# Experts stage: all first weights are asked for ahead of the second ones, and the router runs while they come

## The chip, the cores and the metric

One core of one Trainium2 chip runs the whole kernel in one launch. The metric is the device time of that launch in microseconds (us), the median of several runs.

## The reference

The kernel computes a two-layer decoder over `x` of 8 sequences x 256 rows x 256 features, as six stages one after the other: gated linear attention, cross attention, mixture of experts, rotary attention, memory attention and a routed feed-forward. Each stage adds its result to its input and normalises the rows. The change is in the third stage, whose reference is, cut to its core:

```python
logits = jnp.einsum('th,eh->te', x, gate_weight)             # 32 router columns
probs = jax.nn.softmax(logits, axis=-1)
top_val, top_idx = jax.lax.top_k(probs, 8)
top_val = top_val / jnp.sum(top_val, axis=-1, keepdims=True)
onehot = jax.nn.one_hot(merge_groups[top_idx], 8)
w_tg = jnp.einsum('tk,tkg->tg', top_val, onehot)             # a weight for each of 8 groups
gu = gate_up_proj[dominant_experts]                          # 8 x (192 x 256): "first weights"
dn = down_proj[dominant_experts]                             # 8 x (256 x 96): "second weights"
gate, up = jnp.split(jnp.einsum('th,goh->tgo', x, gu), 2, axis=-1)
y = jnp.einsum('tgi,ghi->tgh', jax.nn.silu(gate) * up, dn)
out = jnp.einsum('tg,tgh->th', w_tg, y)
x = _layernorm(x + out)
```

Which eight experts are used is known only when `dominant_experts` has been read.

## The kernel before

Each stage is a function that writes one program for each engine; a barrier of all engines stands between stages (`close`), so a stage starts when the one before it has stored its rows. In `experts_stage` (from line 1352) the work goes by sequence i = 0 to 7 and by half-sequence n = 0 to 15 (128 rows each, `st` = n mod 2).

**SyncE (SP)** issues every load. It loads the list of experts (`dom`), x of sequence 0, the router's weights `gw` and the merge list `mg`. Then, for each of the 8 experts, it reads the expert's number into a register (line 1407), issues the load of its first weights into `gu_in` (line 1408, 192 KB) and then one or two loads of its second weights into `dn_in` (line 1414, 12 in all, since 96 rows may cross a tile of 128 partitions). Behind these come x of sequences 1 and 2 (line 1399), then the weights of the next stage, rotary (`early.loads`, line 2201 on). All of the weights' loads count on one semaphore, `w_loaded`, and `W_ALL` is their total.

**TensorE (PE)** turns x of sequence 0 (`turn_x`, line 1454), waits for `W_ALL`, computes the router's logits (line 1464, 8 matmuls in float32), waits for `w_ready` 3, computes the first half of the hidden values (`hidden(0, 0)`, line 1477, 12 matmuls), then `selected(0)` and `weights(0)` (lines 1485 and 1491, which turn the chosen probabilities and sum them by group), then `hidden(0, 1)`. Its loop over n then goes `turn(n-1)`, `down_product(n-2)`, `turn_x(i+1)` for even n, `hidden(n+1, 0)`, logits or group weights of the next sequence, `hidden(n+1, 1)`. So `turn_x(1)` is the first step of the loop, at n = 0, and the second weights are first used by `down_product(0)` at n = 2.

**ScalarE (ACT)** copies the turned x out (lines 1553 and 1556), waits for `W_ALL`, rounds the first weights to float16 (line 1582, `gu_hi`, one instruction for each of two chunks of features), the second ones (line 1583, `dn_hi`), then takes the exponentials (line 1563), then the silu of both halves (line 1570).

**VectorE (DVE)** waits for `W_ALL` ahead of all its work. It makes the group table, the low part of x, the remainders `gu_lo` (line 1698, two instructions) and `dn_lo` (line 1701), and only then the maxima of the logits (line 1611), the choice of eight (lines 1619 to 1633), the copy of the turned choice (line 1635), the weights by group (line 1640) and the products (line 1651). Every matmul of weights takes three passes (high x high, high x low, low x high).

**GpSimd (POOL)** has little in this part; later in the stage it prepares rotary's weights together with ACT (`early.weigh`, `early.hi`, `early.lo`, lines 2256 to 2266), a piece for each n from n = 2 on.

Of the kernel before, what the change touches and what calls it, by code (L numbers as in the profile page):

```python
# [21 lines left out]
ALU = mybir.AluOpType  # L22
ACT = mybir.ActivationFunctionType
AX_X = mybir.AxisListType.X

P = 128
# [4 lines left out]
DC = D // P  # L31
# [10 lines left out]
def one(ap, i):  # L42

    return ap[bass.ds(i, 1)].squeeze(0)
# [494 lines left out]
class CrossEarly:  # L539

    WSCALE = 64.0
# [810 lines left out]
def experts_stage(k, x_in, x_out, early, gate_w, gate_up, down, merge, dominant):  # L1352
# [3 lines left out]
    E, I = down.shape[0], down.shape[1]  # L1356
    GR = dominant.shape[1]
    KT = GR * I // P
    PASSES = ((0, 0), (0, 1), (1, 0))
    WSCALE, ASCALE = 64.0, 8.0  # L1360
    NH = B * ST
    s = Stage(k, "experts", x_in, x_out)
# [5 lines left out]
    dom = s.sb("dom", [1, GR], I32)  # L1368
# [12 lines left out]
     selT_ps, selT_ready, w_ps, wt_ready, rts_made) = (s.sem(n) for n in (  # L1381
        "w_loaded", "dom_loaded", "const_ready", "w_hi", "w_ready", "lg_ps", "nmx_ready", "e_ready", "top_made",
        "left_made", "sel_made", "selT_ps", "selT_ready", "w_ps", "wt_ready", "rts_made"))
    bn_made, mv_made = s.sem("bn_made"), s.sem("mv_made")
    h_ps, silu_ready, a_made, t_ps, t_hi, t_lo, y_ps, xT_hi = (s.sem(n) for n in (
        "h_ps", "silu_ready", "a_made", "t_ps", "t_hi", "t_lo", "y_ps", "xT_hi"))
    TB, YB, MB = 4, 6, 7
    W2 = 2 * 2 * I
    HALF = GR // 2
    hid = ps[:, 0:4, 0:W2].rearrange("p b (g o) -> p b g o", g=2)  # L1390
    turned = ps[:, TB:TB + 2, :].rearrange("p b n -> p (b n)")[:, 0:KT * P]
    misc = ps[:, MB, :]
# [2 lines left out]
    with nc.Block() as block:  # L1395
        @block.sync
        def _(sp):
            def load(i):
                sp.dma_start(xin[i % 3][:], one(s.x_in, i)).then_inc(x_in_slot[i % 3], 16)

            sp.dma_start(dom[:], dominant).then_inc(dom_loaded, 16)
            load(0)
            sp.dma_start(gw[:], gate_w.rearrange("(c p) n -> p c n", p=P)).then_inc(w_loaded, 16)
            sp.dma_start(mg[:], merge).then_inc(w_loaded, 16)
            sp.wait_ge(dom_loaded, 16)
            for n in range(GR):
                x = sp.value_load(dom[0:1, n:n + 1], min_val=0, max_val=E - 1)
                sp.dma_start(gu_in[:, :, n * 2 * I:(n + 1) * 2 * I],
                             one(gate_up, x).rearrange("(c p) o -> p c o", p=P)).then_inc(w_loaded, 16)
                first, end = n * I, (n + 1) * I  # L1410
                while first < end:
                    t, p0 = divmod(first, P)
                    m = min(end - first, P - p0)
                    sp.dma_start(dn_in[p0:p0 + m, t, :], one(down, x)[first - n * I:first - n * I + m, :])\
                      .then_inc(w_loaded, 16)
                    first += m
            load(1)
            load(2)
            early.loads(sp)
            for i in range(B):  # L1420
                if i + 3 < B:
                    sp.wait_ge(s.z_made, i + 2)
                    load(i + 3)
                s.store_x(sp, i)
                if i == 2:
                    sp.wait_ge(s.xo_stored, 16 * 2)
                    early.load_x0(sp, s.x_out)
            early.all_loaded(sp)
            sp.wait_ge(s.xo_stored, 16 * (B + 1))

        pieces = sum((n * I + I - 1) // P - n * I // P + 1 for n in range(GR))
        W_ALL = 16 * (2 + GR + pieces)

        @block.gpsimd
        def _(pool):
# [11 lines left out]
        def _(pe):  # L1447
# [58 lines left out]
            def down_product(n):  # L1506
                i, st = divmod(n, ST)
                pe.wait_ge(t_lo, n + 1)
                if st == 0:
                    pe.wait_ge(s.z_made, i + 1)  # L1510
                for t in range(KT):
                    for lp, rp in PASSES:
                        last = pe.matmul(ps[:, YB, st * D:(st + 1) * D], aT[n % 2][lp][:, t, :], dn[rp][:, t, :],
                                         start=t + lp + rp == 0, stop=t == KT - 1 and lp == 1)
                last.then_inc(y_ps, 1)

            turn_x(0)
            pe.wait_ge(w_loaded, W_ALL)
            logits(0)
            pe.wait_ge(w_ready, 3)  # L1520
            hidden(0, 0)
            pe.wait_ge(const_ready, 2)
            selected(0)
            weights(0)
            hidden(0, 1)
            for n in range(NH):
                i, st = divmod(n, ST)
# [19 lines left out]
        @block.scalar  # L1547
        def _(act):
            def turned_x(i):
                act.wait_ge(s.xT_ps, i + 1)  # L1550
                if i >= 1:
                    act.wait_ge(lg_ps, i)
                act.copy(s.xT[:].rearrange("p c s -> p (c s)"), ps[:, TB, :]).then_inc(xT_hi, 1)
                if i >= 2:
                    act.wait_ge(h_ps, 4 * (i - 1))
                act.copy(xT_p[i % 2][0][:].rearrange("p c s -> p (c s)"), ps[:, TB, :]).then_inc(xT_hi, 1)

            def exps(i):
                act.wait_ge(nmx_ready, i + 1)
                if i >= 1:  # L1560
                    act.wait_ge(sel_made, i)
                for st in range(ST):
                    last = act.activation(e[:, st, :], LG[:, st * E:(st + 1) * E], ACT.Exp, bias=nmx[:, st:st + 1])
                last.then_inc(e_ready, 1)

            def silu(n, half):
                act.wait_ge(h_ps, 2 * n + half + 1)
                if n >= 2:
                    act.wait_ge(a_made, 2 * (n - 2) + half + 1)
                act.activation(g[n % 2][:, HALF * half:HALF * (half + 1), :].rearrange("p (b g) i -> p b g i", g=2),  # L1570
                               hid[:, 2 * half:2 * half + 2, :, 0:I], ACT.Silu, scale=1.0 / WSCALE).then_inc(silu_ready, 1)

            def turned_hi(n):
                act.wait_ge(t_ps, n + 1)
                if n >= 2:
                    act.wait_ge(y_ps, n - 1)
                act.copy(aT[n % 2][0][:].rearrange("p t s -> p (t s)"), turned).then_inc(t_hi, 1)

            turned_x(0)
            act.wait_ge(w_loaded, W_ALL)  # L1580
            for dc in range(DC):
                act.activation(gu[0][:, dc, :], gu_in[:, dc, :], ACT.Copy, scale=WSCALE).then_inc(w_hi, 1)
            act.activation(dn[0][:], dn_in[:], ACT.Copy, scale=WSCALE).then_inc(w_hi, 1)
            exps(0)
            silu(0, 0)
            silu(0, 1)
            for n in range(NH):
                i, st = divmod(n, ST)
                if n >= 1:
                    turned_hi(n - 1)  # L1590
                if st == 0 and i + 1 < B:
                    turned_x(i + 1)
                if n + 1 < NH:
                    if st == 0 and i + 1 < B:
                        exps(i + 1)
                    silu(n + 1, 0)
                    silu(n + 1, 1)
                if 0 <= n - 3 < len(early.order):
                    early.hi(act, n - 3)
            turned_hi(NH - 1)  # L1600

        @block.vector
        def _(dve):
# [82 lines left out]
                last.then_inc(s.xo_ready, 1)  # L1686

            s.credits(dve)
            dve.wait_ge(w_loaded, W_ALL)
            dve.wait_ge(const_ready, 1)  # L1690
            dve.tensor_copy(mgf[:], mg[:])
            dve.tensor_copy(gf[:], gi[:]).then_inc(s.own2, 1)
            dve.wait_ge(s.own2, 1)
            dve.tensor_scalar(group[:], gf[:], mgf[:], None, ALU.is_equal).then_inc(const_ready, 1)
            turned_x(0)
            for dc in range(DC):
                dve.wait_ge(w_hi, dc + 1)
                dve.scalar_tensor_tensor(gu[1][:, dc, :], gu_in[:, dc, :], WSCALE, gu[0][:, dc, :], ALU.mult,
                                         ALU.subtract).then_inc(w_ready, 1)
            dve.wait_ge(w_hi, 3)  # L1700
            dve.scalar_tensor_tensor(dn[1][:], dn_in[:], WSCALE, dn[0][:], ALU.mult, ALU.subtract).then_inc(w_ready, 1)
            maxima(0)
            select(0)
            selected(0)
            weigh(0)
            products(0, 0)
            products(0, 1)
            for n in range(NH):
                i, st = divmod(n, ST)
                if n >= 1:  # L1710
                    turned_lo(n - 1)
                if st == 0:
                    if i + 1 < B:
                        turned_x(i + 1)
                        maxima(i + 1)
                        select(i + 1)
                elif i + 1 < B:
                    selected(i + 1)
                if st == 1 and i >= 1:
                    residual(i - 1)  # L1720
                if st == 1 and i + 1 < B:
                    weigh(i + 1)
                if n + 1 < NH:
                    products(n + 1, 0)
                    products(n + 1, 1)
                if st == 1 and i >= 1:
                    statistics(i - 1)
                if st == 0 and i >= 2:
                    normalised(i - 2)
# [1467 lines left out]
```

## Time and profile before

| what | value |
|---|---|
| median of 3 runs | 3088.36 us (3087.08 to 3092.89) |
| time of the profiled execution | 3079.99 us |
| its span in the trace | 3078.2 us |
| mean granted TensorE clock | 0.973 |
| PE, DVE, ACT, POOL busy | 92%, 71%, 60%, 63% of the span |

The span is the stretch from the first to the last instruction that the profiler recorded; 1.8 us of the execution's time lie around it. All places in the trace are given in us from the start of the span. The experts stage begins at about 2028 with its first load, and ends with its last store, issued at 2198.69.

### The profile page before, as it was taken

To read this page: it belongs to the slowest core of one execution; us is meant where nothing else is said; L and a number is where in the kernel's file an instruction comes from. 1 tells how busy PE (TensorE), PEld (TensorE's weight loads), DVE (VectorE), ACT (ScalarE), POOL (GpSimd) and SP (SyncE) were. 2 spreads that over 40 slices of the span, in tenths; PEclk is the share of its full clock that TensorE was granted. 3 is DMA by queue.
4 is the path that set the end of the run, shared out by engine and by line. 5 is a ranking of instruction groups with operands and counts; after the bars stand their busy time and mean duration, and the time that the engine had idled before them with its cause. 6 is when DMAs were issued, how large, how long until landed. Compare 5 with 4: busy or idle time off the path is not lost. (4 is left out here: it accounts for less than half of the span.)

```text
span 3078.2 us, 64997 instructions
## 1 busy us (share of the span) xinstructions
PE 2829.1 (92%) x21844; PEld 1999.6 (65%) x21844; DVE 2193.1 (71%) x6543; ACT 1832.6 (60%) x4200; POOL 1932.1 (63%) x1844
## 2 busy tenths in 40 slices
PE   7889999999989999989989999959699999978889
PEld 6747757757757757757757757736467667765666
DVE  4567767767767767777767767736488888864656
ACT  6746646646646646646646645636377777765553
POOL 2358768768768767767767767713466666657831
PEclk9899999999999999999999999979899999998999
DMA  4017627627627627627527626540245444536600
GB/s 149 28 31 140 107 49 142 107 49 144 104 50 144 104 47 147 102 51 146 101 48 146 103 49 120 103 132 31 68 82 93 84 89 85 90 71 217 195 30 28
DMA packets 794888, 293.15 MB, mean 95 GB/s; under 512 B 720945, under 2 KB 768569, under 8 KB 794557
## 3 DMA queue, kind: packets, MB, share of 16 engines
q1 hardware_dynamic: 794558, 288.98, 46.4%
q8 instruction: 179, 2.93, 0.4%
q14 instruction: 151, 1.23, 0.1%
HBM read 100.13 MB, written 12.58 MB: 37 GB/s over the span
## 5 line engine op out<-in xcount | busy, mean ns | idle before, releaser
L1042 PE MATMUL ps<-cross_pT_sb,cross_v_sb 128*128 128x256 f16 (+1 forms) x4992 | 701.2, 273 | 4.0 <-DVE cross_pT_sb L1257 4.0
L1144 ACT ACTIVATE cross_sc_sb<-cross_sc_sb,cross_nmx_sb 128x1024 f32<-128x1024 f32 (+1 forms) x512 | 493.7, 964 | 201.3 <-DVE cross_nmx_sb L1282 199.1
L892 POOL TENSOR_TENSOR cross_stage_sb<-cross_sc_sb,cross_stage_sb 128x1024 f16<-128x1024 f32 x256 | 545.4, 2131 | 20.5
L1042 PEld LDWEIGHTS ps<-cross_pT_sb,cross_v_sb 128*128 128x128 f16 (+1 forms) x4992 | 471.8, 98 | 119.2 <-DVE cross_pT_sb L1257 5.1
L1277 DVE CUSTOM_DVE_ANT_0 cross_sc_sb<-ps,cross_mask_sb,cross_nm_sb 128x512 f32<-128x512 f32 (+1 forms) x768 | 451.7, 588 | 59.0 <-PE ps L1004 57.3
L890 POOL CAST cross_stage_sb<-cross_sc_sb 128x1024 f16<-128x1024 f32 x256 | 265.3, 1036 | 344.8 <-ACT cross_sc_sb L1144 344.1
L1257 DVE TENSOR_TENSOR cross_pT_sb<-ps,cross_pT_sb 128x512 f16<-128x512 f32 (+1 forms) x512 | 248.9, 486 | 159.6 <-ACT cross_pT_sb L1127 159.6
L1004 PE MATMUL ps<-cross_kT_lo_sb,cross_qT_hi_sb 128*128 128x512 f16 (+1 forms) x1024 | 343.2, 335 | 0.0
L1004 PE MATMUL ps<-cross_kT_hi_sb,cross_qT_lo_sb 128*128 128x512 f16 (+1 forms) x1024 | 342.1, 334 | 0.0
L1004 PE MATMUL ps<-cross_kT_hi_sb,cross_qT_hi_sb 128*128 128x512 f16 (+1 forms) x1024 | 341.2, 335 | 0.8 <-DVE cross_nm_sb L1277 0.8
L1127 ACT CAST cross_pT_sb<-ps 128x512 f16<-128x512 f32 (+1 forms) x512 | 212.2, 414 | 121.5 <-PE ps L1013 121.2
L2611 ACT ACTIVATE rotary_sc_sb<-rotary_sc_sb,rotary_nm_sb 128x128 f32<-128x128 f32 (+1 forms) x512 | 228.1, 449 | 40.0 <-DVE rotary_nm_sb L2680 38.3
L1013 PE MATMUL ps<-ident,cross_sc_sb 128*128 128x128 f32 (+1 forms) x1280 | 224.4, 273 | 10.2 <-DVE cross_v_sb L1249 8.7
L1013 PEld LDWEIGHTS ps<-ident,cross_sc_sb 128*128 128x128 f32 (+1 forms) x1280 | 160.3, 141 | 78.3 <-issue 20.4
L1277 DVE CUSTOM_DVE_ANT_0 cross_sc_sb<-ps,cross_mask_sb 128x512 f32<-128x512 f32 x256 | 176.8, 691 | 16.8 <-PE ps L1004 15.9
L2414 POOL TENSOR_TENSOR rotary_rot_sb<-rotary_byc_sb,rotary_bys_sb 128x512 f32<-128x512 f32 x80 | 101.5, 1270 | 132.5 <-DVE rotary_bys_sb L2670 132.5
L874 POOL TENSOR_TENSOR cross_rr_sb<-cross_rr_sb,neg_half 128x4 f32<-128x4 f32 x168 | 173.8, 1035 | 14.0
L2619 ACT ACTIVATE rotary_pT_hi_sb<-ps 128x384 f16<-128x384 f32 x256 | 123.0, 481 | 77.2 <-PE ps L2534 77.2
L2680 DVE CUSTOM_DVE_ANT_0 rotary_sc_sb<-ps,rotary_cm_sb 128x128 f32<-128x128 f32 (+1 forms) x512 | 159.9, 349 | 5.1 <-PE ps L2525 5.1
L2534 PE MATMUL ps<-ident,rotary_sc_sb 128*128 128x128 f32 x768 | 134.9, 285 | 30.2 <-ACT rotary_sc_sb L2611 27.5
L1004 PEld LDWEIGHTS ps<-cross_kT_hi_sb,cross_qT_lo_sb 128*128 128x128 f16 x1024 | 101.0, 99 | 91.9 <-issue 1.7
L2685 DVE SCALAR_TENSOR_TENSOR rotary_pT_lo_sb<-ps,rotary_pT_hi_sb 128x384 f16<-128x384 f32 x256 | 141.0, 551 | 21.1 <-ACT rotary_pT_hi_sb L2619 19.4
(428 smaller groups left out, 7351.9 us busy)
## 6 DMA issues: line engine op xcount, KB each, us to landing
cross_bq_sb<-x_bq SPq DMA_DIRECT2D x64, 256.0 KB, 3.8
memory_c_in_sb<-ctxT SPq DMA_DIRECT2D x8, 1601.0 KB, 7.2
cross_c_in_sb<-ctxT SPq DMA_DIRECT2D x24, 512.0 KB, 5.8
memory_v_in_sb<-ctx SPq DMA_DIRECT2D x8, 1536.0 KB
cross_mask_sb<-mask SPq DMA_DIRECT2D x45, 256.0 KB, 3.1
cross_pT_sb<-cross_stage_sb SPq DMA_TRANSPOSE x512, 3.2
cross_wq_in_sb<-x_wq SPq DMA_DIRECT2D x4, 512.0 KB, 8.8
cross_wo_in_sb<-x_wo SPq DMA_DIRECT2D x4, 512.0 KB, 9.7
```

Source lines behind the costliest of these rows:

```text
L874: pool.tensor_tensor(rr[0:m, x % 4, :], rr[0:m, x % 4, :], k.neg_half[0:m, 0:NKV], ALU.pow)\
L890: pool.tensor_copy(hi, p).then_inc(split_hi, 1)
L892: pool.tensor_tensor(lo, p, hi, ALU.subtract).then_inc(split_lo, 1)
L1004: last = pe.matmul(out[:, 0:w], qT[u % 2][q][:, (n % G) * P:(n % G + 1) * P], kT[kk][:, g, e0:e0 + w], start=q + kk == 0, stop=q == 1)
L1013: last = pe.transpose(t_bank(x)[0:rows[e], (e % G) * P:(e % G + 1) * P], sc[n % 3][:, e * P:e * P + rows[e]], ident[:])
L1042: last = pe.matmul(ps[:, OB[m % 2], 0:2 * P], v[vv][0:rows[e], e, g * HD:(g + 1) * HD], pT(m % 2, pp, e)[0:rows[e]].rearrange("p g s -> p ...
L1127: act.copy(pT_p[m % 2][0][0:r, G * j - DT:G * j - DT + ne, n % 2, :], t_bank(x)[0:r, 0:ne * P].rearrange("p (e s) -> p e s", e=ne)).then_i ...
L1144: act.activation(piece, piece, ACT.Exp, bias=nmx[:, n % 3:n % 3 + 1], scale=-1.0, accum_out=sums[:, n, part:part + 1]).then_inc(exp_done i ...
L1257: dve.tensor_tensor(lo, t_bank(x)[0:r, 0:ne * P].rearrange("p (e s) -> p e s", e=ne), hi, ALU.subtract)\
L1277: dve.tensor_tensor_reduce(sc[n % 3][:, e0:e0 + w], s_bank(x)[:, 0:w], mask[:, e0:e0 + w], -1.0, 3.0e38 if c == 0 else nm[:, n % 3, c - 1: ...
L2611: last = act.activation(part, part, ACT.Exp, bias=nm[:, m % 4, st:st + 1], scale=-1.0, accum_out=sums[:, n, st:st + 1])
L2680: dve.tensor_tensor_reduce(sc[m % 4][:, a:b], ps[:, SCB[m % 2], a:b], cm[:, a:b], -SCALE, 3.0e38, ALU.add, ALU.min, nm[:, m % 4, st:st + 1 ...
```

## The change

- SP first issues the eight loads of first weights, keeping the eight expert numbers in registers, and then the twelve loads of second weights. The first ones count on two semaphores, `gu_loaded[0]` for experts 0 to 3 and `gu_loaded[1]` for experts 4 to 7; the second ones on `dn_loaded`; `w_loaded` counts the router's two small loads alone (`W_SMALL`).
- `gu_hi` and `gu_lo` are made for each half of the experts (both feature chunks at once) in place of each feature chunk.
- PE, ACT and DVE do the router's work ahead of the first weights' splitting. `hidden(0, 0)` waits for `w_ready` 1, `hidden(0, 1)` for 2, and `down_product(0)` for 3. `dn_hi` stands behind the silu of both halves, `dn_lo` behind the products of both.

```diff
             sp.wait_ge(dom_loaded, 16)
+            which = []
             for n in range(GR):
-                x = sp.value_load(dom[0:1, n:n + 1], min_val=0, max_val=E - 1)
+                which.append(sp.value_load(dom[0:1, n:n + 1], min_val=0, max_val=E - 1))
                 sp.dma_start(gu_in[:, :, n * 2 * I:(n + 1) * 2 * I],
-                             one(gate_up, x).rearrange("(c p) o -> p c o", p=P)).then_inc(w_loaded, 16)
+                             one(gate_up, which[n]).rearrange("(c p) o -> p c o", p=P)).then_inc(gu_loaded[n // HALF], 16)
+            for n, x in enumerate(which):
                 first, end = n * I, (n + 1) * I
...
-                      .then_inc(w_loaded, 16)
+                      .then_inc(dn_loaded, 16)
...
-        W_ALL = 16 * (2 + GR + pieces)
+        W_SMALL, GU_HALF, DN_ALL = 16 * 2, 16 * HALF, 16 * pieces
...
                 pe.wait_ge(t_lo, n + 1)
+                if n == 0:
+                    pe.wait_ge(w_ready, 3)
...
             turn_x(0)
-            pe.wait_ge(w_loaded, W_ALL)
+            pe.wait_ge(w_loaded, W_SMALL)
             logits(0)
-            pe.wait_ge(w_ready, 3)
-            hidden(0, 0)
             pe.wait_ge(const_ready, 2)
             selected(0)
             weights(0)
+            pe.wait_ge(w_ready, 1)
+            hidden(0, 0)
+            pe.wait_ge(w_ready, 2)
             hidden(0, 1)
...
             turned_x(0)
-            act.wait_ge(w_loaded, W_ALL)
-            for dc in range(DC):
-                act.activation(gu[0][:, dc, :], gu_in[:, dc, :], ACT.Copy, scale=WSCALE).then_inc(w_hi, 1)
-            act.activation(dn[0][:], dn_in[:], ACT.Copy, scale=WSCALE).then_inc(w_hi, 1)
             exps(0)
+            for h, x in enumerate(halves):
+                act.wait_ge(gu_loaded[h], GU_HALF)
+                act.activation(gu[0][:, :, x], gu_in[:, :, x], ACT.Copy, scale=WSCALE).then_inc(w_hi, 1)
             silu(0, 0)
             silu(0, 1)
+            act.wait_ge(dn_loaded, DN_ALL)
+            act.activation(dn[0][:], dn_in[:], ACT.Copy, scale=WSCALE).then_inc(w_hi, 1)
...
-            dve.wait_ge(w_loaded, W_ALL)
+            dve.wait_ge(w_loaded, W_SMALL)
...
             turned_x(0)
-            for dc in range(DC):
-                dve.wait_ge(w_hi, dc + 1)
-                dve.scalar_tensor_tensor(gu[1][:, dc, :], gu_in[:, dc, :], WSCALE, gu[0][:, dc, :], ALU.mult,
-                                         ALU.subtract).then_inc(w_ready, 1)
-            dve.wait_ge(w_hi, 3)
-            dve.scalar_tensor_tensor(dn[1][:], dn_in[:], WSCALE, dn[0][:], ALU.mult, ALU.subtract).then_inc(w_ready, 1)
             maxima(0)
             select(0)
             selected(0)
             weigh(0)
+            for h, x in enumerate(halves):
+                dve.wait_ge(w_hi, h + 1)
+                dve.scalar_tensor_tensor(gu[1][:, :, x], gu_in[:, :, x], WSCALE, gu[0][:, :, x], ALU.mult,
+                                         ALU.subtract).then_inc(w_ready, 1)
             products(0, 0)
             products(0, 1)
+            dve.wait_ge(w_hi, 3)
+            dve.scalar_tensor_tensor(dn[1][:], dn_in[:], WSCALE, dn[0][:], ALU.mult, ALU.subtract).then_inc(w_ready, 1)
```

## Rows read from the trace of the kernel before

**Rows 1.** Waits from 2026 to 2066: total us, times, longest.

```profile
PE ps L1464 <- DMA experts_dn_in_sb<-e_dn: 16.1, 1, 16.1
PE ps L1477 <- DVE experts_dn_lo_sb L1701: 4.7, 1, 4.7
```

**Rows 2.** Windows: length, busy of PE, PEld, DVE, ACT, POOL, granted clock, DMA share, GB/s.

```profile
2055.00:2063.00 8.00, 7.50 (x41) 4.44 (x40) 3.52 (x21) 3.45 (x7) 0.00 (x0) 0.84 1.07 374
2071.00:2079.00 8.00, 7.99 (x62) 6.07 (x61) 3.78 (x11) 3.89 (x6) 0.00 (x0) 1.00 0.00 1
```

**Rows 3.** Timeline of SP's queue, 2030 to 2047: start, duration of issuing, line.

```profile
2030.65 0.40 SPq L1408 DMA_DIRECT2D experts_gu_in_sb<-e_gu  x1
...
2037.26 0.38 SPq L1408 DMA_DIRECT2D experts_gu_in_sb<-e_gu  x1
2037.82 0.34 SPq L1414 DMA_DIRECT2D experts_dn_in_sb<-e_dn  x1
2038.91 0.38 SPq L1408 DMA_DIRECT2D experts_gu_in_sb<-e_gu  x1
...
2045.88 0.33 SPq L1414 DMA_DIRECT2D experts_dn_in_sb<-e_dn  x1
2046.26 0.43 SPq L1399 DMA_DIRECT2D experts_xr_sb<-rows  x1
```

**Rows 4.** DMA issues from 2024 to 2060: KB, median us to landing.

```profile
rotary_wo_in_sb<-r_wo SPq DMA_DIRECT2D x4, 512.0 KB, 10.6
...
experts_xb_sb<-rows SPq DMA_DIRECT2D x1, 256.0 KB, 2.7
...
experts_xr_sb<-rows SPq DMA_DIRECT2D x1, 256.0 KB, 3.7
```

**Rows 5.** Timeline of PE, ACT and DVE, 2032 to 2062: start, us, instructions.

```profile
2032.62 0.59 ACT L1556 CAST experts_xT_hi_sb<-ps 128x512 f16<-128x512 f32 x1
...
2048.15 2.86 ACT L1582 ACTIVATE experts_gu_hi_sb<-experts_gu_in_sb 128x1536 f16<-128x1536 f32 x2 [14.93 <-DMA experts_dn_in_sb<-e_dn]
...
2048.17 1.92 PE L1464 MATMUL ps<-experts_gw_sb,experts_xT_sb 128*128 128x32 f32 x8 [16.06 <-DMA experts_dn_in_sb<-e_dn]
...
2049.66 3.43 DVE L1698 SCALAR_TENSOR_TENSOR experts_gu_lo_sb<-experts_gu_in_sb,experts_gu_hi_sb 128x1536 f16<-128x1536 f32 x2 [0.45 <-ACT experts_gu_hi_sb L1582]
2050.91 1.47 ACT L1583 ACTIVATE experts_dn_hi_sb<-experts_dn_in_sb 128x1536 f16<-128x1536 f32 x1
...
2053.01 1.75 DVE L1701 SCALAR_TENSOR_TENSOR experts_dn_lo_sb<-experts_dn_in_sb,experts_dn_hi_sb 128x1536 f16<-128x1536 f32 x1
2054.68 0.22 DVE L1611 TENSOR_REDUCE experts_nmx_sb<-ps 128x2 f32<-128x64 f32 x1
...
2054.81 0.50 PE L1477 MATMUL ps<-experts_gu_hi_sb,experts_xT_hi_sb 128*128 128x384 f16 x1 [4.73 <-DVE experts_dn_lo_sb L1701]
...
2056.54 0.17 DVE L1633 RECIPROCAL experts_rts_sb<-experts_tsum_sb 128x2 f32<-128x2 f32 x1
...
2057.64 0.33 PE L1477 MATMUL ps<-experts_gu_hi_sb,experts_xT_hi_sb 128*128 128x384 f16 x1
...
2058.54 0.41 DVE L1635 COPY experts_selT_sb<-ps 32x256 f32<-32x256 f32 x1 [1.84 <-PE ps L1485]
...
2059.66 0.17 DVE L1640 SCALAR_TENSOR_TENSOR experts_wt_sb<-ps,experts_rts_sb 128x16 f32<-128x16 f32 x1 [0.70 <-PE ps L1491]
...
2061.51 0.60 PE L1454 MATMUL ps<-ident,experts_xr_sb 128*128 128x128 f32 x4
```

**Rows 6.** Windows on both sides of a fall of the clock, cross attention.

```profile
446.50:449.93 3.43, 1.56 (x8) 0.56 (x7) 2.70 (x7) 2.16 (x7) 3.35 (x3) 1.00 0.38 70
449.93:453.34 3.41, 3.41 (x14) 1.90 (x13) 1.18 (x3) 1.28 (x2) 0.52 (x1) 0.50 0.68 126
```

**Rows 7.** Rotary's loads: issuing time in ns (least, median, most), first and last start.

```profile
L2201 SPq DMA_DIRECT2D rotary_wo_in_sb<-r_wo x4: 527/1916/2449, 2052.3 to 2057.9; - x4
```

**Rows 8.** Timeline of ACT: the first use of a weight of rotary.

```profile
2089.09 1.05 ACT L2256 ACTIVATE rotary_wk_hi_sb<-rotary_wk_in_sb 128x1024 f16<-128x1024 f32 x1
```

More of the change, by code:

```diff
@@ L1383, in experts_stage @@
         "left_made", "sel_made", "selT_ps", "selT_ready", "w_ps", "wt_ready", "rts_made"))
-    bn_made, mv_made = s.sem("bn_made"), s.sem("mv_made")
+    bn_made, mv_made, dn_loaded = s.sem("bn_made"), s.sem("mv_made"), s.sem("dn_loaded")
+    gu_loaded = [s.sem(f"gu_loaded{h}") for h in range(2)]
     h_ps, silu_ready, a_made, t_ps, t_hi, t_lo, y_ps, xT_hi = (s.sem(n) for n in (
@@ L1389, in experts_stage @@
     HALF = GR // 2
+    halves = [slice(HALF * 2 * I * h, HALF * 2 * I * (h + 1)) for h in range(2)]
     hid = ps[:, 0:4, 0:W2].rearrange("p b (g o) -> p b g o", g=2)
```

## The prediction

> **What bounds the kernel now.** The kernel is six stages behind barriers, so I went straight to the start of the third one and asked when TensorE begins to work without a pause. I read four views in this order: the waits, the windows, SP's timeline, and the timeline of the other engines.
>
> The waits show two stalls of PE [rows 1]. It stood 16.1 us before the first logits, until a load of second weights landed, and 4.7 us before the first hidden values, until DVE had split the second weights. Neither the logits nor the hidden values read those weights. From 2055 on PE is busy 7.50 of 8 us, and from 2071 7.99 of 8 [rows 2]: from there the stage runs at PE's pace, and a microsecond gained ahead of the loop is kept, one for one. So the question is how much earlier the loop starts. Its first step is the turning of x of sequence 1, at 2061.51 [rows 5].
>
> SP's timeline shows who makes the weights late [rows 3]. The twenty loads of weights are issued from 2030.65 to 2046.21, and the last, issued at 2045.88, lets the splitting start at 2048.15 [rows 5], 2.3 us later. SP's own issuing is the limit there, since the landing follows the last issue so closely. The load of x of sequence 1 is the next in that queue, at 2046.26 [rows 3].
>
> **The change, part by part.** *Order of loads.* A pair of one first and one second load takes 2038.91 - 2037.26 = 1.65 us. From the end of the second load's issue (2037.82 + 0.34 = 2038.16) to the next first load are 0.75 us, the reading of the expert's number; with 0.38 for its own issue a first load alone takes 1.13 us [rows 3]. The fourth is then issued at 2030.65 + 3 x 1.13 = 2034.0, the eighth at 2030.65 + 7 x 1.13 = 2038.6. For issue to landing I have 2.3 us (the last second weights, above) and 2.7 and 3.7 us (256 KB of x) [rows 4]; I take 2.5, nearest to 192 KB, so the halves land at 2036.5 and 2041.1, with 2036.3 to 2037.7 and 2040.9 to 2042.3 as ends. The number of SP's instructions is unchanged: the last second weights still land at about 2048.15, and x of sequence 1 is still issued at about 2046.26. Nothing behind it on SP's queue moves.
>
> *The router ahead.* Its small loads were issued before 2030 and should be there by 2032.7, when ACT has made its first copy of x (the second one starts at 2032.62) [rows 5]. The logits then take 1.92 us, to 2034.7. Maxima, exponentials and choice took 2056.54 - 2054.68 = 1.86 us, giving 2036.5; turning the choice, 0.6 us at the low clock (an estimate: twice a part of the 0.42 us between the last hidden product and the copy at 2058.54); copy to weights by group 2059.83 - 2058.54 = 1.29 us, say 1.4 at the low clock: 2038.5. In all this the engines were idle before, so it costs nothing, and it takes work out of the stretch after 2054. DVE is in order, so `gu_lo` is queued behind this chain, and PE waits for it.
>
> *Splitting by halves.* The instructions have the same 1536 elements, so 1.4 us each on ACT and 1.7 on DVE [rows 5]. Half 0: ACT 2036.5 to 2038.0, DVE, free at 2038.5, to 2040.2. `hidden(0, 0)` starts there in place of 2054.81. Half 1: ACT 2041.1 to 2042.5, DVE to 2044.3; `hidden(0, 1)` follows. Twelve matmuls take 3.8 us at the low clock (one each 0.32 us, from the starts between 2054.81 and 2057.64) and 2.0 at the high one. So PE is through with both halves between 2046.3 and 2048.2.
>
> *What is late next.* x of sequence 1. With the 3.7 us that the same load took [rows 4] it lands at 2046.26 + 3.7 = 2050.0, and all of PE's queue stands behind it, since its turning is the loop's first step. PE waits 1.8 to 3.7 us. The loop starts at 2050.0 in place of 2061.5: **11.5 us** earlier. The first weights are therefore not the last word: they could land up to 2 us later at no cost.
>
> For the landing, the Trainium skill (DMA: Bandwidth & Descriptors, Anatomy of one DMA) puts a fixed cost of about 2.0 us and bytes over 436 GB/s on a transfer of its GpSimd path, 2.6 us for 256 KB. By it, as an estimate, the loop would start at 2048.9 and the sum be 1.1 us better; the row of this very load says 3.7, and the sum keeps that.
>
> *The second weights.* `dn_hi` runs on ACT at 2048.2 to 2049.6 and `dn_lo` on DVE to 2051.4. Both then have to take x of sequence 1: ACT at 2050.6 at the earliest, DVE one microsecond later (two copies of 0.5 us each ahead of it). So they lie in the wait for x, at no cost; if the weights came 1 us later they would add 0 to 1 us. `down_product(0)`, two steps later, comes far behind.
>
> *The clock.* In the stretch before 449.93 PE was busy 1.56 of 3.43 us, and the clock, 1.00 until then, stood at 0.50 for the next 3.41 us [rows 6]. A pause of 1.8 to 3.7 us before the loop can do the same, or can meet a clock that has not yet risen. Before, the loop started at 1.00 (a hidden product at 2057.64 already takes 0.33 us). The ends are 0, and a full 3.41 us at half speed, 1.7 us; a second such stretch would double that. I take 1.2, nearer the loss, since the pause is as long as the one in the row.
>
> **Sum:** 11.5 - 1.2 = 10.3 us less. Of the profiled execution's 3079.99 us, 3069.7; from the median of the runs shown, which lies 8.4 us higher, 3088.36 - 10.3 = **3078**.
>
> **Rivals.** (a) The clock stays up over the pause: 11.5 us, 3077. For it: the pause may be only 1.8 us. (b) The router's chain or the splits end after 2050, by late small loads or a burst of eight first loads that lands slowly, or the clock stays low for two such stretches: 2 to 4 us given back, 3081. Against it stand the 1.8 to 3.7 us of slack. (c) Nothing gained: the gain is met later by something with a time of its own. The candidate is rotary's weights, whose loads stand where they did. The last large one is issued by 2057.9 + 2.4 and lands within about 10.6 us, at 2071 [rows 4, 7]; the first use is at 2089.09 [rows 8], 2078 after the change, and of the first-loaded one. They would have to be 7 us later to matter: 3088. (d) Slower: SP is held by full queues. Rotary's loads show this, up to 2449 ns for one issue [rows 7]. If the eight first loads back to back did it, each of the twenty issues would take up to 2.0 us more, 40 us in all, and x of sequence 1 would land up to 40 us late: 3088 + 28 = 3116. It decides from 11.5 / 20 = 0.6 us more for each issue. Against it: 192 KB in 1.13 us are 174 GB/s, while the DMA engines moved 374 GB/s in the window from 2055 [rows 2].
>
> **How the numbers follow.** Chances: the forecast 0.62, (a) 0.17, (b) 0.12, (c) 0.06, (d) 0.03. A measurement of this kernel can tell about 0.2%, 6.2 us, from no change; its three runs lie 5.8 us apart. The forecast's terms give a gain of 8.1 (clock lost twice) to 12.6 us (x lands 1 us sooner), and the medians' own scatter adds some 1.5 us: 3074 to 3083, which holds (a) and most of (b). Faster by over 0.2%: nearly all of forecast and (a), most of (b): 0.85. Within 0.2%: (c), the rest of (b): 0.11. Slower: (d) with scatter: 0.04.
>
> **What would show it.** The logits at 2032.7 (from the same stage start), `hidden(0, 0)` at 2040 to 2041, `hidden(0, 1)` at 2044 to 2045, and a wait of PE for the load of x of sequence 1 of 2 to 4 us, ending at 2050; all later marks about 10 us earlier. Wrong would be: the eight first issues wider apart than 1.13 us, PE waiting at `hidden(0, 1)` past 2050, or a stage end (last store issued at 2198.69 before) that has moved by less than the loop's start.

## The result, and the profile after

The changed kernel took 3078.64 us (median of 6 runs, 3073.68 to 3085.37) beside 3090.24 us of the kernel before (6 runs, 3087.08 to 3095.36): a ratio of 0.996, 95% interval 0.9944 to 0.9975. The forecast was 3078, 10.3 us less; the medians lie 11.6 us apart.

The two profiled spans differ by far less, 3078.2 and 3076.5 us, so they first have to be taken apart by stages. Two instructions on SP's timeline mark the stage: the issue of its first load, and the issue of the load of x with which the rotary stage begins. For the kernel before:

```profile
2027.88 0.30 SPq L1401 DMA_DIRECT2D experts_dom_sb<-e_dom  x1
...
2202.14 0.37 SPq L2361 DMA_DIRECT2D rotary_xb_sb<-rows  x1
```

and for the changed one, with the queue's work between them (these rows answer to [rows 3]; a row with x8 runs from the start of the first issue to the end of the last):

```profile
2035.06 0.30 SPq L1403 DMA_DIRECT2D experts_dom_sb<-e_dom  x1
...
2037.85 8.42 SPq L1411 DMA_DIRECT2D experts_gu_in_sb<-e_gu  x8
2046.45 6.84 SPq L1418 DMA_DIRECT2D experts_dn_in_sb<-e_dn  x12
2053.34 0.43 SPq L1401 DMA_DIRECT2D experts_xr_sb<-rows  x1
...
2196.76 0.37 SPq L2369 DMA_DIRECT2D rotary_xb_sb<-rows  x1
```

The stage took 2202.14 - 2027.88 = 174.26 us before and 161.70 after: **12.56 us less**. Ahead of it, in code that the diff doesn't touch, this execution was 2035.06 - 2027.88 = 7.18 us longer, and behind it (876.06 and 879.74 us to the end of the span) 3.68 us longer: -12.56 + 7.18 + 3.68 = -1.70. From here on, places in the stage are counted from the issue of its first load.

PE's waits in the changed kernel (columns as in [rows 1]), from 2036 to 2066:

```profile
PE ps L1481 <- DVE experts_gu_lo_sb L1710: 2.1, 1, 2.1
...
PE ps L1489 <- DVE experts_sel_sb L1635: 2.0, 1, 2.0
...
PE ps L1458 <- DMA experts_xr_sb<-rows: 1.5, 1, 1.5
...
PE ps L1468 <- ACT experts_xT_sb L1560: 0.8, 1, 0.8
```

Where PE stood 16.1 and 4.7 us there are now pieces of 2.1 us and less, and the wait for the load of x of sequence 1 is new. (The wait for x of sequence 0, 11.2 us at the stage's start, is the same in both kernels and left out.) The timeline of PE, ACT and DVE, which answers to [rows 5]:

```profile
2039.97 1.89 PE L1468 MATMUL ps<-experts_gw_sb,experts_xT_sb 128*128 128x32 f32 x8 [0.77 <-ACT experts_xT_sb L1560]
2043.90 1.48 ACT L1590 ACTIVATE experts_gu_hi_sb<-experts_gu_in_sb 128x1536 f16<-128x1536 f32 x1 [1.28 <-DMA experts_gu_in_sb<-e_gu]
2044.98 1.02 PE L1495 MATMUL ps<-experts_group_sb,experts_selT_sb 32*128 32x8 f32 x4 [0.50 <-DVE experts_selT_sb L1643]
2046.24 1.76 DVE L1710 SCALAR_TENSOR_TENSOR experts_gu_lo_sb<-experts_gu_in_sb,experts_gu_hi_sb 128x1536 f16<-128x1536 f32 x1
2048.06 0.50 PE L1481 MATMUL ps<-experts_gu_hi_sb,experts_xT_hi_sb 128*128 128x384 f16 x1 [2.06 <-DVE experts_gu_lo_sb L1710]
2048.52 1.48 ACT L1590 ACTIVATE experts_gu_hi_sb<-experts_gu_in_sb 128x1536 f16<-128x1536 f32 x1 [3.13 <-DMA experts_gu_in_sb<-e_gu]
2050.04 1.76 DVE L1710 SCALAR_TENSOR_TENSOR experts_gu_lo_sb<-experts_gu_in_sb,experts_gu_hi_sb 128x1536 f16<-128x1536 f32 x1 [2.04 <-ACT experts_gu_hi_sb L1590]
2052.83 0.41 PE L1481 MATMUL ps<-experts_gu_hi_sb,experts_xT_hi_sb 128*128 128x384 f16 x1
2054.97 1.48 ACT L1594 ACTIVATE experts_dn_hi_sb<-experts_dn_in_sb 128x1536 f16<-128x1536 f32 x1
2056.02 0.66 PE L1458 MATMUL ps<-ident,experts_xr_sb 128*128 128x128 f32 x4 [1.48 <-DMA experts_xr_sb<-rows]
2056.72 0.59 ACT L1560 COPY experts_xT_sb<-ps 128x512 f32<-128x512 f32 x1 [0.27 <-PE ps L1458]
```

Read from the stage's start, the logits begin at 4.9 us (20.3 before), the hidden values at 13.0 (26.9), and the loop at 2056.02 - 2035.06 = 20.96 (33.63). The loop's start moved by 12.67 us and the stage's end by 12.56: behind the start nothing was given back. The windows (columns as in [rows 2]) show the clock up over the new wait; the seventh number is the granted clock:

```profile
2055.00:2063.00 8.00, 6.24 (x44) 4.49 (x44) 5.55 (x22) 7.03 (x11) 0.00 (x0) 1.00 0.79 267
2063.00:2071.00 8.00, 7.81 (x57) 5.66 (x58) 5.26 (x18) 1.86 (x4) 0.00 (x0) 1.00 1.07 371
```

### The profile page after: what moved, and what is told of

It reads as the page before. It is cut to its first block and busy times, and to the rows that moved or that the text cites. A ratio compares the mean times of both kernels' runs of the same rounds, so it can differ in the third digit from the quotient of the medians.

```text
span 3076.5 us, 64997 instructions
## 1 busy us (share of the span) xinstructions
PE 2840.2 (92%) x21844; PEld 2005.3 (65%) x21844; DVE 2193.0 (71%) x6543; ACT 1833.7 (60%) x4200; POOL 1934.4 (63%) x1844
```

## The experiments

The table has each profiled execution: the issue of the stage's first load, the first hidden value, the loop's start (turning x of sequence 1), the stage's length, the time of x of sequence 1 from issue to landing, and the execution's own time. Columns three to five are differences of starts on the timelines. Each kernel is explained below; best_timed is the same program as x1_dnpool.

| kernel | first load at | hidden from | loop start | stage | x landing | us |
|---|---|---|---|---|---|---|
| before | 2027.88 | 26.93 | 33.63 | 174.26 | 3.7 | 3079.99 |
| again_before | 2030.02 | 27.01 | 34.46 | 175.14 | 3.7 | 3086.78 |
| after | 2035.06 | 13.00 | 20.96 | 161.70 | 2.6 | 3078.16 |
| again_after | 2028.34 | 13.08 | 21.06 | 161.85 | 2.7 | 3076.64 |
| order_only | 2031.46 | 26.57 | 34.11 | 174.86 | 2.9 | 3088.39 |
| order_undone | 2032.78 | 15.43 | 27.33 | 169.08 | 3.7 | 3088.07 |
| router_late | 2032.22 | 12.14 | 23.71 | 165.48 | 2.7 | 3077.45 |
| halves_together | 2030.58 | 16.91 | 23.05 | 164.70 | 2.7 | 3077.25 |
| x1_behind | 2027.21 | 13.09 | 26.27 | 168.86 | 6.5 | 3078.97 |
| x1_ahead | 2030.99 | 13.00 | 19.30 | 161.48 | 3.2 | 3074.05 |
| x1_dnpool | 2032.57 | 13.09 | 18.73 | 159.44 | 3.0 | 3068.12 |
| best_timed (same) | 2029.38 | 13.10 | 19.81 | 161.03 | 3.1 | 3080.52 |
| x1_dnpool_warm | 2028.95 | 13.15 | 18.76 | 159.41 | 2.9 | 3077.28 |
| two_queues | 2028.80 | 13.21 | 18.57 | 159.30 | 2.6 | 3066.67 |

**The same two kernels again** (no edit).

> The kernel before once more, to see what differs between two executions of the same program. Places count from the issue of the experts stage's first load. Theory (the gain sits in the experts stage, the rest of the difference between two spans is scatter of the other stages): loop start at 33.6 us and stage length (first load of experts to first load of rotary) 174.3 us, both within 1 us, while the whole span may differ by 5 us. Rival (the other stages changed too, through the new code): their lengths repeat those of the profile before within 1 us, and so differ from those after.

> The changed kernel once more. Theory: loop start at 21.0 us from the stage's first load, stage length 161.7 us within 1 us, a gain of 12.6 in the stage; the earlier stages (2035.1 us to the first load of experts, 7.2 more than in the profile before) come out anywhere within 10 us. Rival (the new code makes the earlier stages slower): 2035 again within 1 us. If the clock falls in PE's wait for x, which it did not in the first profile, the loop's first part is up to 1.7 us longer.

The stage repeats within 0.9 us before and 0.15 us after. The point at which it begins does not: over all fourteen executions it lies between 2027.21 and 2035.06, with one and the same code ahead of it. So the 7.18 us are scatter, the rival (the new code slows other stages) falls, and one profile's span says nothing about a change of this size. The stage says much more, though not to within a microsecond: one further pair of the same program, x1_dnpool and best_timed below, lies 1.6 us apart. Of the two executions before, the second one's clock rose later, more than 30.8 us into the stage in place of 29.5 (the first hidden matmul of under 0.5 us), and the loop starts 0.8 us later.

**The order of loads alone.** The kernel before, with all first weights issued ahead of the second ones:

```diff
             for n in range(GR):
-                x = sp.value_load(...)
+                which.append(sp.value_load(...))
                 sp.dma_start(gu_in[...], ...).then_inc(w_loaded, 16)
+            for n, x in enumerate(which):
```

> The kernel before with its loads in the new order alone: all first weights, then all second ones, and every engine still waits for all of them. Theory (the order gives nothing by itself, only the waits that it allows to be split do): loop start at 33.6, stage 174.3 us, within 0.5. Rival (eight loads of the same kind in a row are issued or moved faster or slower): off by over 0.5 us either way.

174.86 us. That is 0.56 above the expected 174.3 and so just outside the 0.5 that I had allowed, but between the two executions before (174.26 and 175.14): no gain from the order shows while every engine waits for everything. PE's waits (as in [rows 1]) are still these:

```profile
PE ps L1466 <- DMA experts_dn_in_sb<-e_dn: 15.6, 1, 15.6
...
PE ps L1479 <- DVE experts_dn_lo_sb L1703: 4.7, 1, 4.7
```

PE waited 0.5 us less for the loads, and the hidden values began 0.4 us earlier than before; the stage doesn't show it.

**The order undone, the rest kept.**

```diff
-            which = []
             for n in range(GR):
-                which.append(sp.value_load(...))
+                x = sp.value_load(...)
                 sp.dma_start(gu_in[...], ...).then_inc(gu_loaded[n // HALF], 16)
-            for n, x in enumerate(which):
```

> The changed kernel with the loads in the old, mixed order; split waits, halves and the early router stay. Theory: the fourth first weights are issued at 9.4 and land at 11.9, the eighth at 17.5 and land at 20.0; with 3.2 us for the two splits the hidden values begin at 15.1 and 23.2, and the loop at 25.2, 4.3 later than with the new order; stage 166 to 167 us. Rival (the early router is nearly all of the gain, since the weights' order is hidden): loop start at 21 to 22, stage under 163.

The stage is 7.4 us longer than with the new order, 2 to 3 more than expected, and the rival is out. Undoing the order gives up 7.4 of the 12.6 us, where the order alone brought nothing; the other parts without it keep 174.26 - 169.08 = 5.2 us. The rows of PE and DVE show the part that I had left out (idle time before, in brackets):

```profile
2051.70 0.45 PE L1479 MATMUL ps<-experts_gu_hi_sb,experts_xT_lo_sb 128*128 128x384 f16 x1
...
2054.48 1.76 DVE L1708 SCALAR_TENSOR_TENSOR experts_gu_lo_sb<-experts_gu_in_sb,experts_gu_hi_sb 128x1536 f16<-128x1536 f32 x1 [6.33 <-ACT experts_gu_hi_sb L1588]
...
2056.30 0.50 PE L1479 MATMUL ps<-experts_gu_hi_sb,experts_xT_hi_sb 128*128 128x384 f16 x1 [4.15 <-DVE experts_gu_lo_sb L1708]
2056.59 0.53 PE L1479 MATMUL ps<-experts_gu_lo_sb,experts_xT_hi_sb 128*128 128x384 f16 x1
```

The second half begins at 23.5, as expected (23.2). But PE had stood for 4.15 us, and its matmuls take 0.50 to 0.53 us again, 0.32 from start to start: the half lasts 3.8 us and not 2.0. The windows (columns as in [rows 2]) show that the clock had been up early in the wait and was down in the second half:

```profile
2052.10:2054.00 1.90, 0.05 (x1) 0.00 (x0) 0.00 (x0) 1.03 (x1) 0.00 (x0) 1.00 0.76 187
...
2056.30:2060.10 3.80, 3.80 (x12) 1.86 (x13) 0.97 (x4) 0.00 (x0) 0.00 (x0) 0.50 0.83 315
```

So this wait for data was paid a second time in the clock, with 1.8 us. The loop starts 6.4 us later than in the changed kernel, and the stage is 7.4 us longer. The last 1.0 us is the clock's too: the turning of x (1.06 us) and the first hidden matmuls of the loop (0.53 us) still run at the lower level.

**The router late**, behind the splits, with the new loads and waits:

```diff
 # PE
             logits(0)
-            pe.wait_ge(const_ready, 2)
-            selected(0)
-            weights(0)
             pe.wait_ge(w_ready, 1)
             hidden(0, 0)
+            pe.wait_ge(const_ready, 2)
+            selected(0)
+            weights(0)
 # DVE: the loop over gu_lo moved ahead of maxima, select, selected, weigh
 # ACT: the loop over gu_hi moved ahead of exps(0)
```

> The changed kernel with the router's maxima, exponentials, choice and weights behind the splitting of the first weights, and PE's turning of the choice between the two halves of hidden values, as before the change. Loads and waits are the changed ones. Theory (the router matters only where it does not lie beside the loads): the hidden values begin at 12.1 (0.8 earlier, as DVE is free), but the choice comes at 18.5 and PE's second half at 20.3; loop start at 22.3 to 24, stage 163 to 165 us. Rival (the router ahead is worth its whole 4 to 5 us, as it lay on PE's path before): stage 166 or more. Rival (worth nothing): 161.7.

165.48 us: with the router late the stage is 3.8 us longer, 0.5 above the longest stage expected. The loop starts 2.75 us later. The hidden values began 0.9 us earlier, as expected; then PE stood before its second half until the choice was made (a wait of 2.5 us, after which the second half began at the low clock, its first matmul of 0.34 us at 2055.59):

```profile
PE ps L1489 <- DVE experts_sel_sb L1635: 2.5, 1, 2.5
```

**Both halves waited for together.**

```diff
-            pe.wait_ge(w_ready, 1)
+            pe.wait_ge(w_ready, 2)
             hidden(0, 0)
```

> The changed kernel, but PE waits for both halves of the split first weights ahead of its first hidden values. Theory (PE's 24 first matmuls at the low clock are part of the path, so starting the first half while the second comes is worth 2 to 3 us): hidden values from 16.8, loop start 22.6 to 24.4, stage 163.3 to 165. Rival (x of sequence 1 is what sets the loop's start, with slack before it): loop start 21 to 21.5, stage under 162.2.

164.70 us, inside the expected range. The loop starts 2.1 us later, since all 24 of PE's first matmuls now come after the second split and fourteen of them run at the low clock. The rival would have had this hidden by the wait for x; that wait is 1.5 us.

The stage is 3.0 us longer, 0.9 more than the loop's start moved. ACT copies x of sequence 1 out 1.96 us after PE starts to turn it, against 0.70 us in the changed kernel (2056.72 - 2056.02), because the second weights now stand directly ahead, and PE waits 1.41 us for the next products where it had waited 0.92:

```profile
2054.22 1.48 ACT L1594 ACTIVATE experts_dn_hi_sb<-experts_dn_in_sb 128x1536 f16<-128x1536 f32 x1
2055.59 0.58 ACT L1560 COPY experts_xT_sb<-ps 128x512 f32<-128x512 f32 x1
...
2061.70 0.32 PE L1481 MATMUL ps<-experts_gu_hi_sb,experts_xT_hi_sb 128*128 128x384 f16 x1 [1.41 <-DVE experts_a_sb L1659]
```

This matmul stands 8.07 us behind the loop's start, 7.16 in the changed kernel: the 0.9 us. The same holds for router_late (1.96 and 1.41 us), whose stage grew 1.0 us more than its loop's start moved. Undone one at a time, order, router and halves cost 7.4, 3.8 and 3.0 us. Their sum of 14.2 is more than the gain of 12.6, so these are not shares of it: they hold losses that only the undone kernels have, to the clock and to the second weights on ACT, and the order's 7.4 needs the split waits.

**x of sequence 1 behind rotary's first loads, or ahead of the second weights.**

```diff
 # x1_behind
-            load(1)
-            load(2)
-            early.loads(sp)
+            early.loads(sp, lambda: (load(1), load(2)))   # called behind rotary's second load of 512 KB
 # x1_ahead
+            load(1)
             for n, x in enumerate(which):
...
-            load(1)
             load(2)
```

> The changed kernel with x of sequences 1 and 2 behind rotary's first three loads (the key weights and two of 512 KB). Theory (the loop waits for x one for one): issued 1.45 us later and queued behind 1 MB, landing 2.6 to 5.2 us after its issue, so the loop starts at 22.4 to 25, and the stage is as much longer, 163 to 166 us. Rival (the loop is held by the hidden values or the splits): loop start 21, stage 161.7.

> The changed kernel with the load of x of sequence 1 ahead of the second weights. Theory (ACT takes the second weights first, in order, and they now land 0.4 us later, so only PE's part moves): PE turns x of sequence 1 at 19.3, 1.6 earlier, but ACT copies it out at about 21.8 as before; stage 161.2 to 161.8. Rival (the wait for x is all there is): stage 160.1.

Behind 1 MB, x took 6.5 us to land, 1.3 above my range, and the stage of 168.86 us is 2.9 above its range. PE waited for x:

```profile
PE ps L1456 <- DMA experts_xr_sb<-rows: 7.4, 1, 7.4
```

The loop started 5.3 us later than in the changed kernel, and the stage was 7.2 us longer. The 1.9 us beyond the shift are the clock's: it fell in the longer wait and was at the lower level when the loop began at 2053.48 (the first of these windows lies before the wait's end, the second behind it):

```profile
2050.00:2053.40 3.40, 0.00 (x0) 0.00 (x0) 0.28 (x1) 0.00 (x0) 0.00 (x0) 0.56 1.07 392
2053.40:2056.00 2.60, 2.52 (x10) 1.59 (x11) 0.26 (x1) 1.35 (x3) 0.00 (x0) 0.50 1.05 384
```

Ahead of the second weights, PE turned x 1.66 us earlier, as expected, and the stage gained only 0.2 to 0.4 us, less than one program's scatter. The timeline shows who kept the rest:

```profile
2051.41 1.48 ACT L1594 ACTIVATE experts_dn_hi_sb<-experts_dn_in_sb 128x1536 f16<-128x1536 f32 x1 [0.43 <-DMA experts_dn_in_sb<-e_dn]
2052.80 0.57 ACT L1560 COPY experts_xT_sb<-ps 128x512 f32<-128x512 f32 x1
...
2053.41 1.08 PE L1468 MATMUL ps<-experts_gw_sb,experts_xT_sb 128*128 128x32 f32 x8 [0.58 <-ACT experts_xT_sb L1560]
```

PE turned x at 2030.99 + 19.30 = 2050.29, but ACT first waited for the second weights, rounded them, and copied x out at 2052.80. So two things bound the loop's start in the changed kernel, nearly at the same time: x, and the second weights that stand ahead of it on ACT.

**The second weights on POOL.** POOL is idle there. ACT's and DVE's instruction are replaced, with x ahead:

```diff
+            pool.wait_ge(dn_loaded, DN_ALL)
+            pool.tensor_scalar(dn_in[:], dn_in[:], WSCALE, None, ALU.mult).then_inc(dn_ready, 1)
+            pool.wait_ge(dn_ready, 1)
+            pool.tensor_copy(dn[0][:], dn_in[:]).then_inc(dn_ready, 1)
+            pool.wait_ge(dn_ready, 2)
+            pool.tensor_tensor(dn[1][:], dn_in[:], dn[0][:], ALU.subtract).then_inc(dn_ready, 1)
```

> The kernel with x of sequence 1 ahead, and the splitting of the second weights given to POOL (three instructions on 1536 columns, some 6 us, from 20.3 to 27; first needed at 33). Theory (ahead of this, ACT and DVE were held by the second weights, so the earlier x brought only 0.2 us): ACT copies x of sequence 1 at 20.0, the loop keeps all of the 1.66 us, stage 160.0 to 160.3. Rival (something else holds the loop's first part): stage 161.3 to 161.7.

159.44 us, 0.6 below the expected range. The clock rose 16.3 us into the stage, against 17.8 in x1_ahead; with 19.3 for the loop's start it would have been 160.0. POOL took 8.8 us where I had put 6, and was ready at 29.3, ahead of the first use, which in this run came at 31.0 (33 expected):

```profile
2053.03 4.12 POOL L1444 TENSOR_SCALAR experts_dn_in_sb<-experts_dn_in_sb 128x1536 f32<-128x1536 f32 x1 [20.10 <-DMA experts_dn_in_sb<-e_dn]
2057.23 1.46 POOL L1446 CAST experts_dn_hi_sb<-experts_dn_in_sb 128x1536 f16<-128x1536 f32 x1
2058.78 3.10 POOL L1448 TENSOR_TENSOR experts_dn_lo_sb<-experts_dn_in_sb,experts_dn_hi_sb 128x1536 f16<-128x1536 f32 x1
```

**Matmuls to raise the clock, and a second queue.** Both stand on the kernel of x1_dnpool, and two_queues keeps the added matmuls.

```diff
+            def spin(times):
+                for _ in range(times):
+                    pe.matmul(ps[:, YB, :], xT_p[0][0][:, 0, 0:P], xT_p[0][0][:].rearrange("p c s -> p (c s)"),
+                              start=True, stop=True)
             logits(0)
+            pe.wait_ge(xT_hi, 2)
+            spin(4)
             pe.wait_ge(const_ready, 2)
             selected(0)
             weights(0)
+            spin(5)
 # two_queues, in addition: SP skips experts 5 to 7, and POOL issues them on a semaphore of their own
+            pool.wait_ge(dom_loaded, 16)
+            for n in range(SPLIT, GR):
+                x = pool.value_load(dom[0:1, n:n + 1], min_val=0, max_val=E - 1)
+                pool.dma_start(gu_in[...], ...).then_inc(gu_pooled, 16)
```

> The last kernel with 9 matmuls of 512 columns, whose results nobody reads, on PE between the router's steps (4 behind the logits, 5 behind the weights by group), to raise the clock ahead of the first hidden values. Theory (the low clock costs 1.8 us in the first half, but the second half's weights are split only at 16.8): hidden values from 13.0, first half over by 15, second half 16.8 to 18.8, loop at 18.7 in place of 19.3, stage 159.4 to 159.8. Rival (the extra matmuls delay the router by over 0.6 us and give the gain back): stage 160.1 or more.

> The last kernel with the first weights of experts 5 to 7 issued by POOL, which is idle then, and those of experts 0 to 4 by SP. Theory (issuing on one queue sets when the second half lands): SP's fifth lands at 9.8, POOL's three by 10 to 11; the second half is split by 14.8, and the hidden values run without a pause from 13.0 to 17.0 at the high clock; loop at 17.0, stage 157.6 to 158.2. Rival (POOL's own issuing is slow, or the transfers of two queues share the same engines): the second half lands at 12 to 13 as before, loop 18.7, stage 159.4 or more.

The clock did not do what either expectation took for granted. With the added matmuls the first hidden value still takes 0.50 us and the clock rises only at about 2045, 16 us into the stage (columns of the windows as above):

```profile
2034.00:2037.40 3.40, 3.38 (x12) 2.16 (x12) 1.57 (x8) 0.83 (x3) 0.00 (x0) 0.50 0.64 173
2037.40:2042.00 4.60, 3.78 (x12) 1.63 (x11) 2.82 (x9) 1.48 (x1) 0.00 (x0) 0.50 0.69 191
2042.00:2045.00 3.00, 3.00 (x11) 1.34 (x11) 1.11 (x2) 2.56 (x2) 0.00 (x0) 0.50 0.53 158
```

PE is busy 10.2 of 11 us here, and the clock stays at the lower of its two levels. The stage of 159.41 us lies in the range expected for x1_dnpool_warm, but by luck: the kernel without them took 159.44 us in its first profile. The loop starts where it did there (18.76 and 18.73), though earlier than in that program's other execution (19.81). The rise came at 16.0 and 16.1 us in the two executions with the matmuls, and at 16.3 in x1_dnpool and x1_behind without them: if they bring it forward at all, these executions can't tell it from its scatter. The second queue did what it was for: the second half's split was over at 14.8, as expected,

```profile
2040.20 3.43 DVE L1733 SCALAR_TENSOR_TENSOR experts_gu_lo_sb<-experts_gu_in_sb,experts_gu_hi_sb 128x1536 f16<-128x1536 f32 x2 [0.25 <-ACT experts_gu_hi_sb L1615]
```

and PE ran both halves without a pause, but with nine of the 24 matmuls and part of a tenth at the low clock. So the loop started at 18.57 and not 17.0, and the stage took 159.30 us, 1.1 above the expected range and 0.1 below x1_dnpool_warm. Landing earlier brought no more here, where PE's own first matmuls had become the path.

**The better version, timed** (x ahead, second weights on POOL, nothing else).

> The kernel with x of sequence 1 ahead and the second weights split by POOL, timed in five rounds. Its stage took 159.4 us in its profile, against 174.3 and 175.1 before the change and 161.7 and 161.9 with it, so 15 us less than before: 3090 - 15 = 3075 us, a ratio of 0.995 (0.9935 to 0.9965). Rival (the single profile of 3068 us shows a gain in other stages too): ratio 0.993 or less. Rival (the extra 2.3 us over the change are lost elsewhere): 0.996 or more.

3072.75 us (median of 6) beside 3091.52 (11 runs): 0.994, interval 0.9921 to 0.9959, in the expected range. It beats the kernel before. That it beats the changed kernel (0.996) is not shown by these intervals, which overlap. Its two profiles have a stage of 161.03 and 159.44 us, 0.7 to 2.4 us less than 161.70 and 161.85; that points the same way, but the two lie 1.6 us apart themselves.

## Why the prediction was right, and where it was not

- *Order of loads.* 8.42 - 0.38 us for seven steps are 1.15 us a step (1.13 forecast), and the loads took 2.5 us from issue to landing. ACT's waits ended at 8.8 and 13.5 in the stage; the forecast's 2036.5 and 2041.1 are 8.6 and 13.2. This part held.
- *The router ahead.* The weights by group were made 0.5 us late. Of this 0.3 lay from the copy to the weights (1.69 us for 1.4), where the four small matmuls took 1.02 us at the low clock. The hidden values began at 13.0 (12.3 forecast). It cost nothing at the loop, as PE still had to wait for x.
- *What is late next.* x of sequence 1, as forecast, with a wait of 1.5 us (1.8 to 3.7 forecast). The size of the term failed. I said that nothing behind the weights on SP's queue moves, and took 3.7 us for the landing from [rows 4]. The issue did not move (18.38 and 18.28), but the landing did: it took 3.7 us in all three executions with the mixed order and 2.6 to 2.9 in five with the new one (after, again_after, router_late, halves_together, order_only). In the mixed order 192 KB of first weights and the last second ones are issued within the last microsecond before x; in the new order only small second ones are. With x directly behind the eighth first weights it took 2.9 to 3.2 (x1_ahead, x1_dnpool, best_timed, x1_dnpool_warm); in two_queues, where SP's last first weights were issued over 2 us before x, it took 2.6. That the neighbours in the queue set the landing fits these thirteen, though the last two orders meet at 2.9, and no run tests it alone. So the loop started 1.1 us earlier than in the sum. The Trainium skill (DMA: Bandwidth & Descriptors, Anatomy of one DMA) puts a fixed cost and a rate on a transfer of its GpSimd path, from which I had estimated 2.6 us; this load, issued by SyncE, took 2.6. The row of before, which I preferred, held for the old order alone.
- *The clock.* I took off 1.2 us for a fall in the wait. It did not fall: 1.00 from 2055 on. This was rival (a), with the shorter landing on top. The row that I read this from [rows 6] has two pauses, of 1.0 and 0.9 us, among its 3.43; the pause here was 1.5 us in one piece, and 1.0 us in again_after, where the clock stayed up too. In order_undone and x1_behind, with 4.15 and 7.4 us, it fell. What decides it between these stays open.
- *The sum.* 10.3 + 1.1 + 1.2 = 12.6 us, which is the stage's gain. Two terms of the forecast were wrong, and both in the same direction, so that it was short of the gain by 2.3 us in the stage and by 1.3 us in the medians. That 3078 came within 1 us of 3078.64 is luck in part: the median of the kernel before moved up by 1.9 us meanwhile. One slip in the working: the smallest gain, 8.1 us, with 1.5 us of scatter gives 3082 as the upper end, not 3083.
- *Kept one for one.* The loop's start gained 12.67 us and the stage 12.56: rival (c), rotary's weights, played no part. That PE sets the pace from 2055 on was read from two windows; in the one between them (2063 to 2071) it was busy 7.09 of 8 us, so it is the measured 12.56 us that shows the gain to be kept. Rival (d), full queues, was refuted by the 1.15 us a step.
- *The second weights* cost nothing only because x came late. ACT took them at 19.9, was done at 21.4, and took x at 21.7; x1_ahead, with x sooner, and halves_together and router_late, with PE later, show that otherwise they are the next bound.

## What to carry to other kernels

Wait for each operand where it is first used, and issue the operands in that order. The order alone brought nothing, the split waits with the router and the halves but the old order 5.2 us, all together 12.6. Then ask what the same in-order queue or engine has next, and move that as well: x moved ahead alone brought 0.2 to 0.4 us, since the second weights stood before it on ACT; with these on POOL too it was 2.3 us in one execution and 0.7 in another. (The second weights on POOL alone were not run.) And judge a change of 0.4% by the length of its stage in the trace, which repeated within 0.2, 0.9 and 1.6 us in three pairs here, not by the span: what lies ahead of the stage scattered by 7.9 us, and what lies behind it by 14.1 us between two executions of one program (x1_dnpool and best_timed).

## What the runs showed of the hardware

- The clock rose between 16.0 and 18.8 us into the stage in the eight executions whose hidden values begin at 13.0 to 13.2 (the first hidden matmul of under 0.5 us): after 17.8, again_after 18.8, x1_ahead 17.8, x1_behind 16.3, x1_dnpool 16.3, best_timed 18.5, and with the added matmuls 16.0 and 16.1. x1_dnpool and best_timed are one program: with the later rise its loop started 1.1 us later, and its stage was 1.6 us longer.
- On POOL, multiplying 128 x 1536 float32 numbers in place by a constant took 4.12 us, longer than the subtraction of two operands with a float16 result (3.10) and the plain cast (1.46). On DVE the subtraction with the scaling took 1.76.
- 192 KB loads issued by POOL took 0.7 to 1.0 us each to issue and 4.1 us to land, against 0.38 and 3.5 on SP in the same execution, while both queues were at work, and 2.5 on SP alone.
